# Interleaving the 32-row bias matmuls with the 128-row products in the gate scores of a fused four-layer kernel

### What does this kernel compute?

```python
gates = jax.nn.softmax((x @ W_g.T).reshape(B, T, H, L) * scale, axis=-1)   # H = 16, L = 64
...
scores = jnp.einsum('zhld,bhncd->bhnlc', q, kc) * scale
probs = jax.nn.softmax(scores, axis=-1)
attn = jnp.einsum('bhnlc,bhncd->bhld', probs, vc)
weighted = jnp.einsum('bhld,bthl->bthd', attn, gates)
out = weighted.reshape(B, T, C) @ W_p.T
```

### What does the change do?

For the token tiles the two loops over the four parts of a half become one. Before, the three products of all four parts came first (only the first with `start`), then the four 32-row matmuls (only the last with `stop`). Now each part has its three products and its 32-row matmul at once, with `start` and `stop` for each part. The number and the operands of the matmuls are the same, and so are the waits.

```diff
--- before.py
+++ after.py
@@ -1101,17 +1101,14 @@
                     if u < B:
                         products(nc, out, (key(k_hi, u), key(k_lo, u)), cols(Q_AT + m * 512, 512), last=False, skip=True)
                     for c in range(4):
-                        if u >= B:
-                            products(nc, out[:, c * P:(c + 1) * P], cols(G_AT + (4 * m + c) * P),
-                                     (S.x_hi[:, token(u - B)], S.x_lo[:, token(u - B)]), first=(c == 0), last=False, skip=True)
-                    for c in range(4):
                         part = out[:, c * P:(c + 1) * P]
                         if u < B:
                             last = nc.tensor.matmul(part, neg_k[:, 4 * m + c, :], rows[:, u % 2, :], start=False,
                                                     stop=(c == 3), skip_group_check=True)
                         else:
-                            last = nc.tensor.matmul(part, neg_g[:, 4 * m + c, :], rows[0:PARTS, u % 2, :], start=False,
-                                                    stop=(c == 3), skip_group_check=True)
+                            products(nc, part, cols(G_AT + (4 * m + c) * P), (S.x_hi[:, token(u - B)], S.x_lo[:, token(u - B)]),
+                                     last=False)
+                            last = nc.tensor.matmul(part, neg_g[:, 4 * m + c, :], rows[0:PARTS, u % 2, :], start=False, stop=True)
                     last.then_inc(t_up, 1)
 
             def values(u):
```

### Where does the old version spend its time?

The page is one execution under the profiler, slowest core; times in us unless marked ns, Lnnn a source line. Parts: engine busy times, 40 slices in busy tenths (PEclk is TensorE's granted clock), DMA queues, the critical chain, the costliest instruction groups (busy, mean ns, idle before and its releaser), DMA issues. The chain is left out here.

```text
span 1945.9 us, 46435 instructions
## 1 busy us (share of the span) xinstructions
PE 1721.4 (88%) x16709; PEld 1074.3 (55%) x16714; DVE 1517.8 (78%) x3697; ACT 1262.6 (65%) x3334; POOL 445.9 (23%) x576
## 2 busy tenths in 40 slices
PE   5999977969879999958669999999968999999786
PEld 4999973437634444435544444444436665666454
DVE  4444457967679999878779999999977877788575
ACT  5666646846646655565458888888856666666675
POOL 1000001318411111110011221212223444335333
PEclk9999989969879999969869999999988999999898
DMA  3200005400024444200036666566620000000000
GB/s 81 84 4 4 4 13 212 167 1 2 2 101 173 156 154 172 80 1 1 0 131 246 229 223 236 221 232 229 221 89 23 1 22 23 23 1 1 1 11 15
DMA packets 52158, 174.60 MB, mean 90 GB/s; under 512 B 7233, under 2 KB 32801, under 8 KB 34593
## 3 DMA queue, kind: packets, MB, share of 16 engines
q1 hardware_dynamic: 50848, 170.54, 24.2%
q10 hardware_dynamic: 1152, 1.90, 0.3%
HBM read 167.89 MB, written 2.95 MB: 88 GB/s over the span
## 5 line engine op out<-in xcount | busy, mean ns | idle before, releaser
L864 DVE TENSOR_TENSOR ps<-ps,m_comb 128x512 f32<-128x512 f32 x520 | 363.4, 699 | 23.1 <-DMA m_comb<-m_shares 7.4
L849 DVE TENSOR_TENSOR m_hwlo<-ps,m_hwhi 128x512 f16<-128x512 f32 x520 | 354.0, 681 | 0.3
L825 ACT ACTIVATE m_hwhi<-ps 128x512 f16<-128x512 f32 x520 | 308.3, 593 | 21.4 <-DVE ps L864 19.9
L831 ACT ACTIVATE ps<-ps 128x512 f32<-128x512 f32 x388 | 225.8, 582 | 80.3 <-PE ps L781 80.2
L754 POOL CAST m_whi<-m_stage 128x256 f16<-128x256 f32 (+1 forms) x130 | 55.7, 428 | 902.8 <-PE ps L787 633.1
L781 PE MATMUL ps<-x_hi,m_whi 128*128 128x512 f16 x652 | 249.3, 382 | 10.1 <-DVE m_hwlo L849 6.1
L781 PE MATMUL ps<-x_lo,m_whi 128*128 128x512 f16 x652 | 249.3, 382 | 0.0
L781 PE MATMUL ps<-x_hi,m_wlo 128*128 128x512 f16 x652 | 249.1, 382 | 0.0
L463 DVE TENSOR_TENSOR rn_s_lo<-rn_s_full,rn_s_hi 128x32 f16<-128x32 f32 x512 | 98.5, 192 | 134.3 <-ACT rn_s_full L420 134.3
L787 PE MATMUL ps<-m_hwhi,m_whi 128*128 128x512 f16 x520 | 197.4, 380 | 0.3 <-DVE m_hwlo L849 0.2
L787 PE MATMUL ps<-m_hwlo,m_whi 128*128 128x512 f16 x520 | 197.3, 379 | 0.0
(11 more groups left out here) (452 smaller groups left out, 3994.2 us busy)
## 6 DMA issues: line engine op xcount, KB each, us to landing
m_comb<-m_shares SPq DMA_DIRECT2D x128, 1024.0 KB, 5.0
m_stage<-in_m_w SPq DMA_DIRECT2D x97, 128.0 KB, 4.4
m_stage<-in_m_w SPq DMA_DIRECT2D x33, 192.0 KB, 4.6
kept_lj_w<-in_lj_w SPq DMA_DIRECT2D x6, 1024.0 KB, 4.8
kept_lq_w<-in_lq_w SPq DMA_DIRECT2D x1, 1600.0 KB, 8.0
kept_la_w<-in_la_w SPq DMA_DIRECT2D x1, 1280.0 KB, 5.8
rn_rows<-in_L_attn_rows SPq DMA_DIRECT2D x4, 256.0 KB, 4.4
rn_xs<-rn_xn_hi SPq DMA_DIRECT2D x32, 32.0 KB, 1.9
```

Source lines behind the costliest of these rows:

```text
L825: nc.scalar.activation(hw_hi[:, k % HB, :], weighted(k), ACT.Copy).then_inc(hi_done, 1)
L831: nc.scalar.activation(acted(k), ps[:, 4, :] if gated else bank(k), func).then_inc(act_done, 1)
L849: nc.vector.tensor_tensor(hw_lo[:, k % HB, :], weighted(k), hw_hi[:, k % HB, :], ALU.subtract)\
L864: nc.vector.tensor_tensor(weighted(k), bank(k), comb[:, s, n * QW:(n + 1) * QW], ALU.mult)\
```

### What were the times without the change?

| what | value |
|---|---|
| median of 3 runs | 1947.3 us (1946.04 to 1947.67) |
| the profiled execution | 1947.67 us, span 1945.9 us |
| TensorE busy (PE) | 1721.4 us, 88% of the span, 16709 matmuls |
| VectorE (DVE) / ScalarE (ACT) / GpSimd (POOL) busy | 1517.8 / 1262.6 / 445.9 us |
| the changed line in the old kernel (L1113) | 128 matmuls, 458.8 to 515.1 us |

### What happened to the run time?

The edit cost 1.0% of the run time.

The new kernel takes 1966.7 us (median of 4 runs, 1965.0 to 1968.15) against 1947.26 us of the old one beside it: 1.0101 times as long (95% interval 1.0083 to 1.0118), 19.4 us more. The prediction was 1966.5 us.

A forecast was written before the change was run, and what follows sets the result against it. The prediction took TensorE to bound the kernel where the change acts. Its sum was 1947.3 us plus 19.2 us for 96 more excursions at 0.20 us, 1966.5 us, range 1961 to 1970.

The forecast's parts named there:

- TensorE bounds the stage: Between 458 and 516 us TensorE is busy 57.94 of 58.00 us, so time added there reaches the end one for one.
- each excursion costs 0.095 us on the way in and 0.11 on the way out: Around 32-row matmuls in each half: going from 128-row products and back costs 0.095 + 0.11, about 0.20 us, beside the matmuls.
- its term of 19.2 us: Over the token tiles' halves: four excursions instead of one, 3 x 32 = 96 more at 0.20 us, add 19.2 us.
- The strongest way to the other side: The 0.1 us on either side happens once in a half, so the new order costs nothing: 1947 us; same 0.05.
- nothing is gained or lost by the flags on start and stop: In the token tiles' matmuls the start and stop flags have no row, so nothing is saved for them.
- a 32-row matmul right behind its own products does not wait for them: Products accumulate on the same part without a gap, so a 32-row matmul behind them should have no wait beyond the excursion.

### Why was the prediction right?

What decided the time is the number of times that TensorE changes between weights of 128 rows and of 32 rows. An excursion is the way from the 128-row products to one or more 32-row matmuls and back; the new order makes 96 more of them, at 0.21 us each, on an engine that was busy throughout the changed stage (the gate scores of the 16 token tiles). The 32-row matmuls themselves are 128 in both kernels. The whole effect, and a little more, vanished when the same new order was run with these matmuls padded to 96 rows with zeros: 1943.1 us against 1966.7 with 32 rows and 1946.95 for the old kernel.

- That TensorE bounds the stage, so that what is added to it reaches the end one for one. Right: it was busy 57.4 of 57.5 us before and 77.5 of 77.6 after, at a granted clock of 1.00 both times; the stage grew by 20.1 us and the kernel by 19.4.
- That each excursion costs 0.095 us on the way in and 0.11 on the way out. Right within 0.01 us: in the new kernel a 32-row matmul starts 0.152 us after the product before it, the next product 0.157 us later, and the first step among the products behind it is 0.066, where a plain step is 0.056 (medians over the stage). The stretch from the first to the last 32-row matmul grew from 56.3 to 76.8 us; 0.5 us of that is the first one standing behind 3 products and not 12, which leaves 20.0 us for 96 excursions, 0.208 us each. The forecast took 0.20, so its term of 19.2 us was 0.8 us too small. That the forecast of 1966.5 us met the median of 1966.7 so closely is luck, as single runs lie between 1965.0 and 1968.15 us.
- That the number of excursions counts, and that the price is not due once in a half. Right: with two runs of two 32-row matmuls in each half (32 more excursions than before) the kernel took 1952.93 us against 1946.95, 6.0 us more where 0.208 us each gives 6.7. The strongest way to the other side, a price due once in a half with no change at 1947 us, fell by this and by the result.
- That nothing is gained or lost by the flags on start and stop. Right: the new order with one accumulation group for the bank, as before, took 1967.53 us.
- That a 32-row matmul right behind its own products does not wait for them. Right: the gap ahead of a 32-row matmul is 0.15 us both where the product before it belongs to another part, as in the old order, and where it belongs to its own; with 96 rows in that place the step is 0.05 to 0.06 us. That run keeps bf16 beside f16 as well, so the type isn't the cause either.

Each gap comes with a late weight load. Among products it starts one step ahead of its matmul; on either side of a 32-row matmul it starts 0.01 us ahead of it or less. With 96 rows it was one step ahead again. Why no load goes ahead over a change is not shown. The Trainium skill, "TensorEngine Tiling (Array Packing)", section Key Properties, says that changing the tiling mode, and not only the tile, drains TensorE; the traces agree in the gap of 0.1 us on either side. They do not show the engine run empty: the product at 486.36 us is recorded for 0.22 us, to 486.58, and the 32-row matmul behind it starts at 486.51, though the recorded ends of matmuls are modelled. Section Tiling Modes of that page of the Trainium skill lists heights of 128, 64 and 32 rows; that the 96-row matmuls, which follow on 128-row ones without a gap here, share the mode of 128 rows fits this and is a reading. The page "TensorE: Matmul & The Clock Gate" of the Trainium skill says in its first table that the engine can pull a weight load ahead of running matmuls; the traces agree within one height, and show none ahead over a change between 128 and 32 rows.

One size that was expected later came out smaller: the gain from padding to 96 rows in the old order. 4.8 us were expected and 3.3 were measured (1943.61 against 1946.95 us), with an interval of 1.2 to 4.9 us that still holds 4.8, so the times alone show no miss. The trace has a likely reason for one: the sum took TensorE to stay busy throughout, but in that run it waited 2.9 us in the stage for VectorE, where it had waited 0.5 us in the old kernel.

### What carries over to other kernels?

Before reordering matmuls of different heights, read the starts on both sides of a change of height and count the changes in the old and the new order; where TensorE is busy throughout, as here, the added changes times their price are the added time (96 excursions at 0.208 us, 20.0 us of the stage's 20.1). Group short matmuls into one run, or pad the short operand with rows of zeros until it follows on the tall ones without a gap: here 96 rows in place of 32 gave 1943.61 us with the old order and 1943.1 us with the new one, against 1946.95. The busy time of the engine doesn't show such gaps, as the records draw each matmul over several steps: only the distances of the starts do.

### What did the runs show of the hardware?

A 96-row matmul costs the same step as a 128-row one (0.05 to 0.06 us at 128 columns and a granted clock of 1.00) and follows on one without a gap, while a change from 128-row to 32-row weights costs 0.1 us and the change back 0.1 us. Between 32-row matmuls in a run there is no such price: in the old kernel it was 0.33 us from the start of the first of four to the next product, four plain steps of 0.055 us and the 0.11 us of the way back. A change of the width of the weights seems to have a price as well, which no run took apart from the rest of the transpose: from a run of four 96-row matmuls to a transpose with weights of 32 columns it was 0.32 us, against 0.22 us to a product, and from the transpose to the next matmul with weights of 128 columns 0.16 us. Heights of 64 rows were not run, so where between 32 and 96 the change begins stays open.
